# Rounding the ternary weights: six VectorE operations per tile replaced by two comparisons and a subtraction

## The edit

The bias of ScalarE becomes 0, so that it computes v = w/s. VectorE compares v >= 0.5 and v < -0.5, each giving 0.0 or 1.0 in float32, and subtracts the second from the first; the result, -1, 0 or 1, goes to the store buffer as bf16. The call of `floor_chain` here and the clip are dropped; its calls for activations stay.

```diff
--- before.py
+++ after.py
@@ -444,7 +444,7 @@
                     r.wait("scalar", "dS", ld)
                     E("scalar", lambda S, CW=CW, buf=buf: S.activation(
                         out=buf[:, 0:CW], in_=buf[:, 0:CW], func=AF.Identity,
-                        bias=halfc[:], scale=rscol[:]))
+                        bias=zeroc[:], scale=rscol[:]))
                     sc = r.inc("scalar", "S")
                     r.wait("vector", "S", sc)
                     for sub in range(CW // 1024):
@@ -454,11 +454,15 @@
                         ob = obufs[oi]
                         if obg[oi] is not None:
                             r.wait("vector", "dS", obg[oi])
-                        floor_chain(buf[:, ssl], qst_t[:], 1)
+                        E("vector", lambda V, buf=buf, ssl=ssl: V.scalar_tensor_tensor(
+                            out=qst_b[:], in0=buf[:, ssl], scalar=0.5,
+                            in1=ones_big, op0=ALU.is_ge, op1=ALU.mult))
+                        E("vector", lambda V, buf=buf, ssl=ssl: V.scalar_tensor_tensor(
+                            out=qst_u[:], in0=buf[:, ssl], scalar=-0.5,
+                            in1=ones_big, op0=ALU.is_lt, op1=ALU.mult))
                         VD()
-                        E("vector", lambda V, ob=ob: V.scalar_tensor_tensor(
-                            out=ob[:], in0=qst_t[:], scalar=-1.0, in1=ones_big,
-                            op0=ALU.max, op1=ALU.min))
+                        E("vector", lambda V, ob=ob: V.tensor_tensor(
+                            out=ob[:], in0=qst_b[:], in1=qst_u[:], op=ALU.subtract))
                         vv = r.inc("vector", "V")
                         r.wait("sync", "V", vv)
                         sv = r.dma("sync", "dS",
```

## What the kernel has to compute

```python
def _quant_weight(w):
    s = jnp.clip(jnp.mean(jnp.abs(w)), EPS, None)
    wq = jnp.clip(jnp.round(w / s), -1.0, 1.0) * s      # -1, 0 or 1, times s
    return w + jax.lax.stop_gradient(wq - w)
def _bitlinear(x, w):
    return jnp.einsum('bsi,oi->bso', _quant_act(x), _quant_weight(w))
...
x = x + attention(layernorm(x))
h = gelu(_bitlinear(layernorm(x), w1))                  # w1 [4096, 1024]
y = x + _bitlinear(h, w2)                               # w2 [1024, 4096]
```

## The kernel as it stood

| | us |
|---|---|
| time, median of 3 runs (lowest, highest) | 9502.84 (9499.88, 9511.11) |
| profiled execution: its own time | 9490.88 |
| its span on the slowest core, core 7 (all: 9467.4 to 9489.3) | 9489.3 |
| VectorE busy (share of the span) | 2407.9 (25%) |
| ScalarE busy | 2032.8 (21%) |
| TensorE busy, matmuls | 3231.3 (34%) |

### One profiled run, no edit

One profiled execution on the slowest core, in us unless ns is written; L12 is line 12 of the kernel. 1 busy time (PEld: TensorE's weight loads), 2 busy tenths in 40 slices (PEclk: granted clock), 3 DMA queues, 4 the chain that ended last, 5 costly groups with the idle time before them and its releaser, 6 DMA issues.

```text
span 9489.3 us, 47456 instructions; the slowest of 8 cores (9467.4 to 9489.3 us)
## 1 busy us (share of the span) xinstructions
PE 3231.3 (34%) x12444; PEld 1099.3 (12%) x12444; DVE 2407.9 (25%) x2672; ACT 2032.8 (21%) x2214; POOL 85.1 (1%) x164
## 2 busy tenths in 40 slices
PE   0000002567667400023314504767665100233145
PEld 0000000112222100011102201212221000011022
DVE  0455541000000026436630120000000156266400
ACT  0000000345545101012210002545543000122100
POOL 0000000000000000000000000000000000000000
PEclk9999999778878655566657757878887555666677
DMA  3313112200000140110022222000001410200132
GB/s 68 106 60 110 60 58 57 46 18 22 14 27 14 62 115 27 42 46 22 22 59 77 67 64 54 14 25 15 14 27 47 116 34 28 62 22 22 43 79 73
DMA packets 661835, 459.51 MB, mean 48 GB/s; under 512 B 546242, under 2 KB 579140, under 8 KB 653380
## 3 DMA queue, kind: packets, MB, share of 16 engines
q1 hardware_dynamic: 652868, 447.81, 16.4%
q0 software_dynamic: 8704, 8.66, 0.7%
HBM read 209.23 MB, written 143.79 MB: 37 GB/s over the span
## 4 chain that ended last, share of the span: by engine, by line
DVE 21%; DMA 20%; PE 19%; ACT 15%; SPq 11%; issue 7%; DVEq 4%; ACTq 2%; PEldq 0%; PEld 0%; POOL 0%; POOLq 0%
SPq L103 9%; ACT AR L714 6%; PE PS L963 5%; DMA ARF<-w_in 4%; DVE qst_b L290 3%; DVEq L276 3%; DVE qst_u L298 3%; DVE qst_c L285 3%; PE PS L652 3%; PE PS L695 2%; PE PS L703 2%; SPq L106 2%; PE PS L707 2%; ACT qst_t L926 2%; DVE AR L312 2%
## 5 line engine op out<-in xcount | busy, mean ns | idle before, releaser
L889 PE MATMUL PS<-AR 128*128 128x512 bf16 x2016 | 507.1, 419 | 2427.1 <-DMA AR<-xq_dram 1551.9
L714 ACT ACTIVATE AR<-PS,neg40c 128x1024 bf16<-128x1024 f32 x1024 | 1141.7, 1115 | 481.7 <-PE PS L707 309.2
L762 DVE RECIPROCAL ARF<-ARF 128x32 f32<-128x32 f32 x16 | 5.6, 353 | 2889.2 <-DMA ARF<-ARF 2889.2
L963 PE MATMUL PS<-AR 128*128 128x512 bf16 x1984 | 458.8, 391 | 725.3 <-DMA AR<-hq_dram 664.4
L889 PEld LDWEIGHTS PS<-AR 128*128 128x128 bf16 x2016 | 210.7, 106 | 2724.1 <-issue 2532.5
L695 PE MATMUL PS<-AR 64*128 64x512 bf16 x1024 | 436.3, 426 | 243.9 <-ACTq L92 124.4
L600 PE MATMUL PS<-AR 128*128 128x512 bf16 x448 | 140.6, 466 | 1098.2 <-DMA AR<-wv_bf 1036.4
L703 PE MATMUL PS<-AR,j_sb 128*128 128x512 bf16 x1024 | 440.3, 430 | 0.0
L699 PE MATMUL PS<-AR 64*128 64x512 bf16 x1024 | 437.4, 427 | 0.0
L707 PE MATMUL PS<-AR,j_sb 128*128 128x512 bf16 x1024 | 434.6, 424 | 0.0
L723 PE MATMUL PS<-AR 128*65 128x512 bf16 x1024 | 399.2, 390 | 91.6 <-ACTq L92 91.4
(11 more groups left out here) (113 smaller groups left out, 3748.9 us busy)
## 6 DMA issues: line engine op xcount, KB each, us to landing
ARF<-w_in SPq DMA_DIRECT2D x64, 512.0 KB
ARF<-w_in SPq DMA_DIRECT2D x32, 1024.0 KB
xtile<-x_in SPq DMA_DIRECT2D x64, 512.0 KB
hq_dram<-AR SPq DMA_DIRECT2D x32, 1024.0 KB
AR<-g_dram SPq DMA_DIRECT2D x32, 992.0 KB
x_dram<-x1t SPq DMA_DIRECT2D x32, 512.0 KB
xtile<-x_dram SPq DMA_DIRECT2D x32, 512.0 KB
xtile<-x_dram SPq DMA_DIRECT2D x64, 256.0 KB
```

Of the source, the lines that this page charges most:

```text
L714: E("scalar", lambda S, ewg=ewg, j=j: S.activation(out=ewg[:, 0:1024], in_=PS[:, 1024 * j:1024 * (j + 1)], func=AF.Exp, bias=neg40c[:], sc ...
L889: E("tensor", lambda T, tt=tt, dc=dc, hg=hg: T.matmul(ps[hg], xqT[dc][:, 128 * tt:128 * (tt + 1)], w1qT[dc][:, 512 * hg:512 * (hg + 1)], s ...
L963: T.matmul(ps[bk], hqT[hc][:, 128 * ttl:128 * (ttl + 1)], w2qT[hc][:, 512 * dg:512 * (dg + 1)], start=(hc == 0), stop=False))
```

## Measured

| | before | after |
|---|---|---|
| time, median of 8 runs each (lowest, highest), us | 9504.41 (9499.13, 9519.58) | 9250.13 (9242.12, 9259.0) |
| profiled execution: its own time, us | 9490.88 | 9247.68 |
| span of its slowest core, us | 9489.3 (core 7) | 9246.1 (core 4) |
| VectorE busy, us | 2407.9 | 2173.1 |
| first load of the stage behind the conversion, core 7, us | 1315.1 | 1063.1 |

The account below looks back on a forecast made before the run. The prediction took VectorE's chain between load and store, without overlap, to set the conversion stage's end. 64 tiles times 3.9 us is 250 us; 9503 less 250 is 9253, up to about 9260 with slower loads; predicted 9255 us, 9238 to 9272.

Parts of the forecast that it names:

- The chain of operations lies on the path that sets the stage's end: Second pass of weight conversion: nothing overlaps, so what is cut from VectorE's chain comes off the whole; 250 us over 64 tiles.
- A dependent operation costs 1.29 to 1.30 us from start to start, so three of them 3.9 us per tile: VectorE's chain, second conversion pass: removing conversion, addition and clip saves about 3.9 us per tile, 250 us over 64 tiles.
- The new operations keep the old pace, bf16 output included: VectorE's new 128x1024 operations in the conversion: 1.22 to 1.23 us as now, with no faster pace from bf16 output.
- Two comparisons in a row are spaced by 1.15 us: VectorE's chain in the second conversion pass: an independent pair of operations is spaced by 1.15 us.
- Loads might give back 5 us, since all cores load closer together: Weight loads in the second conversion pass: 0.1 us more on each of 48 loads would give back 5 us.
- The granted clock may move the later stages: Stages behind the conversion: TensorE's granted clock may move the time by a few tenths of a per cent.
- The strongest way to end slower, comparisons three times as long: VectorE's float-input comparisons: 3.8 us each, chain 1.3 us longer per tile, 9586 us; chance of slower 0.015.

## Afterwards

### Why the prediction was right

The main cause of the measured gain is the number of VectorE operations that stand, one after the other, between a weight tile's load and its store in the second pass of the weight conversion. Six became three, the time from the first one to the store's issue fell from 7.725 to 3.825 us (mean over the 64 tiles of eight cores), and 64 tiles times 3.90 us are 250 of the 254 us.

- *The chain of operations lies on the path that sets the stage's end.* Right, and shown. Nothing overlaps there but a store's own transfer and the next load, issued 0.5 us apart: a load is issued only after the store before it, ScalarE waits for the load, VectorE for ScalarE. With three operations put back on that chain the kernel took 1.0005 times the time of the kernel before (0.9992 to 1.0018). With the same three moved behind the store, into VectorE's waits, VectorE was busy for 2406.5 us as it had been before the change (2407.9), yet the kernel took 0.9755 times the old time, against 0.9733 for the change. Busy time is not what was saved; the place on the chain is.
- *A dependent operation costs 1.29 to 1.30 us from start to start, so three of them 3.9 us per tile.* Right: 3.90 was measured. What the operations compute did not matter: three float multiplications in the place of the conversion to int32, the addition and the clip brought the whole time back. For the length of one operation, the Trainium skill, in "VectorE: DVE Perf Modes", gives (N+151)/0.96 ns for a float32 `tensor_tensor` of N elements per partition (section "The TRN2 errata — SBUF-src ops pay a fixed extra latency per instruction"); its estimate here is 1224 ns, and the trace of the kernel before has 1225 for its float32 subtraction.
- *The new operations keep the old pace, bf16 output included.* Right: the comparisons took 1226 and 1218 ns, the subtraction into bf16 1225.
- *Two comparisons in a row are spaced by 1.15 us.* Right: the second one started 1.15 us after the first. Merging the first of them into the subtraction shortened a tile by another 1.15 us, and the kernel took 0.965 times the old time (0.9636 to 0.9664).
- *Loads might give back 5 us, since all cores load closer together.* It did not happen. Over the eight cores, ScalarE's waits for loads fell by 236.4 to 245.2 us, 241 on average. These 46 waits (31 between the one-tile chunks of w1, 15 between the two-tile chunks of w2) span the chains of 61 tiles, and 61 times 3.90 us are 238: the loads took, if anything, 3 us less in all. That is most of what the result has above 250 us, but the two profiled executions differ by 243 us themselves, so they don't settle a remainder of this size. That the forecast of 9255 us came within 5 us of the measured 9250 owes something to luck: this term came out with the other sign, and the later stages scatter by more than 5 us.
- *The granted clock may move the later stages.* It moved nothing that can be seen. From the next stage's first load to the end it took 8174.2 us on core 7 before and 8177.2 after; over the eight cores the difference lay between -13.4 and +19.1 us, +4.6 on average. The mean granted clock of TensorE did fall, from 0.744 to 0.737 on core 7, but in that stretch it was 0.70 in both kernels. In the conversion, with TensorE's matmuls busy for 17 us of it, it was 1.00, the level of 2.4 GHz, and the conversion is now a smaller part of the span.
- *The strongest way to end slower, comparisons three times as long,* has no trace: none took over 1.23 us.

### What to carry to other kernels

Where a stage runs load, compute, store without overlap, every operation between load and store costs its full start-to-start spacing times the tiles, so count operations there and take the spacing from the timeline, not the busy share of the engine: VectorE was busy for a quarter of the span, and 3 of its 6 operations per tile were worth 2.7% of it. The same operations behind the signal that releases the store, where VectorE would mostly have waited, cost about 0.2% (0.9755 against 0.9733). In the words of the Trainium skill ("VectorE: DVE Perf Modes", "Rules for kernel authors"): "Minimize op *count*, not sems"; the runs here agree as to the count, at 1.15 us for an independent and 1.30 for a dependent operation of 128x1024 float32, 64 times each, and none varied the signals.

### What the runs showed of the hardware

A VectorE operation on 128x1024 float32 took 1.22 to 1.23 us in every form that stood in the conversion: conversion to int32, comparison with int32 input, float multiplication, subtraction with bf16 output, one that compares and subtracts at once. So an operation that does two things cost no more than one that does one.

Two comparisons in a row, with nothing between them in the program, overlapped a little: the second started 0.08 us before the first one's recorded end (531.09 against 529.94 + 1.23). A dependent operation started 0.07 us after the end of the one before (532.38 against 531.09 + 1.22); between these two the program has a drain instruction (`VD()` in the code). As far as the runs show, the gap goes with the drain rather than with what an operation reads: of the three operations put behind the store, the first reads nothing that the subtraction before it writes, and yet, with a drain and the store's signal between them, it started 0.17 us after that one's end (901.70 against 900.30 + 1.23). No run took out or put in a drain alone, so this is not settled.
